# A graph network's second layer computed as (adj h) W1 instead of adj (h W1)

**Trace summary.** How to read it: one execution, slowest core, us unless ns; L and a number is a source line. 1 busy time by engine, 2 the same in 40 slices (tenths; PEclk the granted TensorE clock), 3 DMA queues, 4 the chain that set the end, 5 groups by cost and what they waited for, 6 DMA issues and landing times.

```text
span 1590.2 us, 29256 instructions
## 1 busy us (share of the span) xinstructions
PE 1555.6 (98%) x11172; PEld 1448.8 (91%) x11172; DVE 1047.0 (66%) x2470; ACT 788.8 (50%) x1649; POOL 403.2 (25%) x887
## 2 busy tenths in 40 slices
PE   7999999999999999999999999999999999999999
PEld 6899998999989999899998999989999899998998
DVE  4755957559575586746867478674785738766484
ACT  3643736337363473534635355453654537455371
POOL 6122141222312223132322224122250222502211
PEclk9999999999999999999999999999999999999999
DMA  4210302103121031210311102120121201212021
GB/s 133 75 59 1 107 27 80 54 1 107 40 68 54 1 107 40 67 54 15 93 53 54 54 28 80 54 82 25 41 72 62 94 1 56 66 55 66 1 70 38
DMA packets 54986, 88.92 MB, mean 56 GB/s; under 512 B 3392, under 2 KB 21440, under 8 KB 54848
## 3 DMA queue, kind: packets, MB, share of 16 engines
q1 hardware_dynamic: 52896, 85.86, 16.7%
q10 hardware_dynamic: 1952, 1.19, 0.2%
HBM read 78.65 MB, written 8.39 MB: 55 GB/s over the span
## 4 chain that ended last, share of the span: by engine, by line
PE 68%; DVE 17%; DMA 4%; issue 4%; ACT 4%; POOL 2%; ACTq 0%; DVEq 0%; SPq 0%
PE ps L838 22%; PE ps L840 21%; PE ps L839 21%; DMA adj_in<-adjT_dram 4%; PE ps L850 3%; DVE a_work L718 2%; DVE a_lo L711 2%; DVE a_lo L733 2%; DVE a_work L727 2%; DVE p_lo L703 2%; DVE p_work L699 1%; POOL nmr L347 1%; ACT a_work L507 1%; POOL rstd L345 1%; DVE bn L594 1%
## 5 line engine op out<-in xcount | busy, mean ns | idle before, releaser
L838 PE MATMUL ps<-r_hi,a_hi 128*128 128x256 f32 (+1 forms) x2048 | 587.6, 287 | 5.4 <-DVE x L635 2.3
L839 PE MATMUL ps<-r_lo,a_hi 128*128 128x256 f32 x2048 | 576.6, 282 | 0.0
L840 PE MATMUL ps<-r_hi,a_lo 128*128 128x256 f32 (+1 forms) x2048 | 576.6, 282 | 0.0
L838 PEld LDWEIGHTS ps<-r_hi,a_hi 128*128 128x128 f32 x2048 | 385.7, 188 | 15.8 <-issue 11.6
L839 PEld LDWEIGHTS ps<-r_lo,a_hi 128*128 128x128 f32 x2048 | 387.4, 189 | 3.5
L840 PEld LDWEIGHTS ps<-r_hi,a_lo 128*128 128x128 f32 x2048 | 387.1, 189 | 0.0
L343 POOL TENSOR_SCALAR ve<-mv 128x1 f32<-128x1 f32 x248 | 47.7, 192 | 1071.6 <-DVE mv L596 1064.9
L439 ACT ACTIVATE h<-x,nmr,rstd 128x256 f32<-128x256 f32 x192 | 116.3, 607 | 205.9 <-POOL nmr L347 198.5
L600 DVE TENSOR_TENSOR ht_lo<-ps,ht_hi 128x256 fp32r<-128x256 f32 x256 | 106.9, 418 | 154.9 <-ACT ht_hi L444 154.5
L444 ACT CAST ht_hi<-ps 128x256 fp32r<-128x256 f32 x256 | 94.7, 373 | 139.5 <-PE ps L850 139.4
L838 PE MATMUL ps<-r_hi,p_hi 128*128 128x258 f32 x512 | 149.0, 291 | 11.3 <-DVE p_lo L703 11.2
(11 more groups left out here) (123 smaller groups left out, 3262.2 us busy)
## 6 DMA issues: line engine op xcount, KB each, us to landing
adj_in<-adjT_dram SPq DMA_DIRECT2D x128, 512.0 KB, 3.6
out_dram<-x SPq DMA_DIRECT2D x15, 512.0 KB, 2.9
x_in<-x_dram SPq DMA_DIRECT2D x7, 1024.0 KB, 5.8
x_in<-x_dram SPq DMA_DIRECT2D x4, 256.0 KB, 5.1
w_raw<-w_dram SPq DMA_DIRECT2D x1, 512.0 KB, 11.0
wk_raw<-wk_dram SPq DMA_DIRECT2D x1, 512.0 KB, 12.1
bk_raw<-bk_dram SPq DMA_DIRECT2D x1, 384.0 KB, 11.9
wk_raw<-wk_dram ACTq DMA_DIRECT2D x1, 256.0 KB, 4.0
```

The costliest lines, as they stand in the source:

```text
L838: mm(out, a_hi_, b_hi, start=first, stop=False)
L839: mm(out[:, 0:b_lo.shape[-1]], a_hi_, b_lo, start=False, stop=False)
L840: return mm(out, a_lo_, b_hi, start=False, stop=last)
```

**Starting point.**

| what | value |
|---|---|
| time, median of 3 | 1594.72 us (1594.69 to 1594.92) |
| profiled execution | 1592.01 us, span 1590.2 us |
| TensorE matmul busy | 1555.6 us, 98% of the span |
| VectorE, ScalarE, GpSimd busy | 1047.0, 788.8, 403.2 us |
| granted TensorE clock, mean | 0.999 |
| chain that ended last | PE 68%, VectorE 17%, DMA 4% |
| adjacency load, issue to landing | 3.6 us median, 512 KB |
| reciprocal of the degrees, in the batch read | 0.19 us |

**Reference program.**

```python
h = relu(layernorm(x)); q, k, v = h @ Wq.T + bq, h @ Wk.T + bk, h @ Wv.T + bv
w = adj * exp(q @ k.T);        x = x + (w / sum(w)) @ v
h = relu(layernorm(x));        x = x + (adj @ h) @ W1
h = relu(layernorm(x));        agg = adj @ h / maximum(sum(adj), 1e-6)
x = x + relu(concat(h, agg) @ W2.T)
h = relu(layernorm(x));        T = adj * exp(leaky_relu(sj + si)), rows divided by their sums
x = x + relu(h @ Wk[0] + T @ h @ Wk[1] + T @ T @ h @ Wk[2] + biases)
```

**Patch.** The second layer is taken in the other order. Row blocks of h, not transposed, are split into r_hi and r_lo (`h_split`) and are the left operand against 512 columns of the adjacency; the result, (adj h) transposed, is split again (`at_split`) and is the left operand for W1 (`out1`). No block of this layer is transposed, and nothing of it is left for TensorE inside the softmax stage. The ones column goes with the third layer's sums, and `res2` takes the maximum and the reciprocal of the degrees itself: for blocks 0 to 3 at once, then for each block alone (ENDS_DEG). Banks of the accumulators and the orders of the engines are rewritten for this.

```diff
-BLOCKS_PE = "O4 T0 O5 T1 J0 O6 T2 J1 T3 J2 O7 T4 J3 T5 J4 F0 T6 J5 F1 T7 J6 F2 J7 F3 F4 F5 F6 F7"
-BLOCKS_ACT = "N0 H0 N1 N2 H1 R0 N3 H2 R1 N4 H3 R2 N5 H4 R3 N6 H5 R4 H6 R5 N7 H7 R6 R7"
-BLOCKS_DVE = ("X0 S0 X1 S1 X2 S2 H0 X3 S3 H1 X4 S4 R0 H2 R1 X5 S5 H3 X6 S6 R2 H4 R3 X7 S7 H5 R4 H6 R5 "
-              "H7 R6 R7 Q0")
+BLOCKS_PE = ("a0 a1 a2 a3 b0 b1 b2 b3 c4 c5 c6 c7 d4 d5 d6 d7 e4 e5 e6 e7 P0 f4 P1 f5 P2 f6 P3 T0 f7 T1 J0 T2 "
+             "P4 P5 J1 T3 P6 P7 J2 T4 J3 T5 J4 F0 T6 J5 F1 T7 J6 F2 J7 F3 F4 F5 F6 F7")
+BLOCKS_ACT = ("N4 B4 N5 B5 N6 B6 N7 B7 A0 A1 A2 n0 n1 H0 A3 H1 n2 R0 H2 n3 R1 H3 n4 n5 R2 H4 n6 R3 H5 n7 R4 H6 "
+              "R5 H7 R6 R7")
+BLOCKS_DVE = ("x4 s4 x5 s5 x6 s6 B4 x7 s7 B5 B6 B7 A0 A1 X0 S0 A2 X1 S1 X2 S2 X3 H0 S3 A3 H1 X4 S4 R0 H2 X5 S5 "
+              "R1 H3 X6 S6 X7 S7 R2 H4 R3 H5 R4 H6 R5 H7 R6 R7")
...
-TAIL_PE = "E0 E1 T4 E2 T5 E3 J4 T6 J5 T7 F4 J6 F5 J7 F6 F7"
-TAIL_ACT = "N4 N5 H4 N6 H5 N7 R4 H6 R5 H7 R6 R7"
-TAIL_DVE = "X4 S4 X5 X6 S5 X7 S6 S7 H4 H5 R4 H6 R5 H7 R6 R7"
...
+            def h_split(i, l, j):
+                act.wait_ge(h_done, i * LNS + NB + j + 1)
+                sc.copy(r_hi[1][:, j, 0:D], h[:, (NB + j) % HRING]).then_inc(rhi_done, 1)
+
+            def at_split(i, l, k):
+                c, f = divmod(k, 2)
+                act.wait_ge(at_done, i * 4 + k + 1)
+                sc.copy(ht_hi[:, f, chunk(c)], ps[:, AT_BANK + k]).then_inc(athi_done, 1)
...
-            AFTER = {9: [(norm, 0)], 10: [(norm, 1), (norm, 2)], 11: [(ht, 0)],
-                     12: [(ht, 1), (right, 0), (norm, 3)], 13: [(ht, 2), (right, 1)],
-                     14: [(ht, 3), (right, 2)], 15: [(right, 3)]}
-            steps = {"N": norm, "H": ht, "R": right, "C": lambda i, l, c: si_copy(i, c),
+            AFTER = {10: [(norm, 0)], 11: [(norm, 1), (h_split, 0)], 12: [(norm, 2), (h_split, 1)],
+                     13: [(h_split, 2), (norm, 3)], 14: [(h_split, 3)]}
...
+            def h_split(i, l, j):
+                dve.wait_ge(rhi_done, i * LNS + NB + j + 1)
+                ve_.tensor_tensor(r_lo[1][:, j, 0:D], h[:, (NB + j) % HRING], r_hi[1][:, j, 0:D].bitcast(F32),
+                                  ALU.subtract).then_inc(rlo_done, 1)
+
+            def at_split(i, k):
+                c, f = divmod(k, 2)
+                dve.wait_ge(athi_done, i * 4 + k + 1)
+                ve_.tensor_tensor(ht_lo[:, f, chunk(c)], ps[:, AT_BANK + k], ht_hi[:, f, chunk(c)].bitcast(F32),
+                                  ALU.subtract).then_inc(atlo_done, 1)
+
             def res1(i, j):
 
                 dve.wait_ge(res_done, i * RES + L1 + j + 1)
-                ve_.tensor_scalar(den[:, j:j + 1], ps[:, j % ACCS, D:D + 1], DEG_EPS, None,
-                                  ALU.max).then_inc(den_done, 1)
-                ve_.tensor_tensor(x[:, j], ps[:, j % ACCS, 0:D], x[:, j], ALU.add).then_inc(res_read, 1)
-
-            def divide2(i, _):
-
-                dve.wait_ge(den_done, i * DEN + NB)
-                ve_.reciprocal(rden[:], den[:]).then_inc(rden_done, 1)
+                ve_.tensor_tensor(x[:, j], ps[:, OUT1_BANKS[j % 2], 0:D], x[:, j], ALU.add).then_inc(res_read, 1)
 
             def res2(i, j):
                 dve.wait_ge(res_done, i * RES + L2 + j + 1)
-                if j == 0:
-                    dve.wait_ge(rden_done, i * RDEN + len(ENDS) + 1)
+                if j in ENDS_DEG:
+
+                    k, n = slice(j, ENDS_DEG[j]), list(ENDS_DEG).index(j)
+                    dve.wait_ge(res_done, i * RES + L2 + k.stop)
+                    ve_.tensor_scalar(den[:, k], ps[:, bank_of(k), D], DEG_EPS, None, ALU.max).then_inc(den_done, 1)
+                    dve.wait_ge(den_done, i * DEN + n + 1)
+                    ve_.reciprocal(rden[:, k], den[:, k]).then_inc(rden_done, 1)
+                    dve.wait_ge(rden_done, i * RDEN + len(ENDS) + n + 1)
...
+            def agg1(i, c, f, m):
+
+                if m == 0:
+                    pe.wait_ge(alo_done, i * NV + NV // 2 * (c + 1))
+                pe.wait_ge(rlo_done, i * LNS + NB + m + 1)
+                last = three(ps[:, AT_BANK + 2 * c + f], r_hi[1][:, m, blk(f)], r_lo[1][:, m, blk(f)],
+                             a_hi[:, m, chunk(c)], a_lo[:, m, chunk(c)], m == 0, m == NB - 1)
+                if m == NB - 1:
+                    last.then_inc(at_done, 1)
+
+            def out1(i, j):
+
+                pe.wait_ge(atlo_done, i * 4 + 2 * (j // BPC) + 2)
+                if j >= 2:
+                    pe.wait_ge(res_read, i * RES + L1 + j - 1)
+                elif i == 0:
+                    pe.wait_ge(setup_v, SETUP_V)
+                    pe.wait_ge(setup_p, SETUP_P)
+                for fb in range(FB):
+                    last = three(ps[:, OUT1_BANKS[j % 2], 0:D], ht_hi[:, fb, blk(j)], ht_lo[:, fb, blk(j)],
+                                 w1[0][:, fb], w1[1][:, fb], fb == 0, fb == FB - 1)
+                last.then_inc(res_done, 1)
+
             def agg(i, a, m, j, wait=None):
 
                 k = R_OF[a]
                 n = a + j
-                if m == 0 and n >= ACCS and n - L3A not in range(ACCS):
+                if m == 0 and n - L2 in range(2, ACCS):
+                    pe.wait_ge(rlo_done, i * LNS + 2 * NB + j + 1)
+                elif m == 0 and n - L2 >= ACCS and n - L3A not in range(ACCS):
                     pe.wait_ge(res_read, i * RES + n - ACCS + 1)
-                width = D if a in (L2, L3B) else RW
+                width = D if a == L3B else RW
...
+                    elif what in "ab":
+                        for half in range(2):
+                            agg1(i, "ab".index(what), half, j)
+                    elif what in "cdef":
+                        agg1(i, *divmod("cdef".index(what), 2), j)
+                    elif what == "P":
+                        out1(i, j)
...
-            AFTER = {10: [(tr, 0)], 11: [(tr, 1), (pj, 0)], 12: [(tr, 2), (pj, 1)],
-                     13: [(tr, 3), (pj, 2)], 14: [(pj, 3)]}
...
                     weigh(i, t)
-                    for what, j in AFTER.get(t, ()):
-                        what(i, 1, j)
-                run(i, 1, L0, TAIL_PE)
```

More of the change, by code:

```diff
@@ L46 @@
 LNS = 4 * NB
+TRS = 3 * NB
+TR_LAYER = {0: 0, 2: 1, 3: 2, 4: 3}
 RES = 5 * NB
 ENDS = {0: BPC, BPC: BPC + 1, BPC + 1: NB}
-DEN = NB + len(ENDS)
-RDEN = 2 * len(ENDS) + 1
+ENDS_DEG = {0: BPC, **{j: j + 1 for j in range(BPC, NB)}}
+DEN = len(ENDS_DEG) + len(ENDS)
+RDEN = 2 * len(ENDS) + len(ENDS_DEG)
 L0, L1, L2, L3A, L3B = (NB * k for k in range(5))
-BLOCKS_PE = "O4 T0 O5 T1 J0 O6 T2 J1 T3 J2 O7 T4 J3 T5 J4 F0 T6 J5 F1 T7 J6 F2 J7 F3 F4 F5 F6 F7"
-BLOCKS_ACT = "N0 H0 N1 N2 H1 R0 N3 H2 R1 N4 H3 R2 N5 H4 R3 N6 H5 R4 H6 R5 N7 H7 R6 R7"
-BLOCKS_DVE = ("X0 S0 X1 S1 X2 S2 H0 X3 S3 H1 X4 S4 R0 H2 R1 X5 S5 H3 X6 S6 R2 H4 R3 X7 S7 H5 R4 H6 R5 "
-              "H7 R6 R7 Q0")
+BLOCKS_PE = ("a0 a1 a2 a3 b0 b1 b2 b3 c4 c5 c6 c7 d4 d5 d6 d7 e4 e5 e6 e7 P0 f4 P1 f5 P2 f6 P3 T0 f7 T1 J0 T2 "
[4 more added lines that the diff above has]
+              "R1 H3 X6 S6 X7 S7 R2 H4 R3 H5 R4 H6 R5 H7 R6 R7")
 WEIGHTS_PE = ("O4 T0 O5 T1 J0 O6 T2 J1 I0 T3 J2 T4 I1 O7 J3 I2 T5 I3 G0 J4 G1 T6 J5 I4 T7 J6 G2 I5 J7 "
@@ L206, in gnn_program @@
         si_done, si_read = sem("si_done"), sem("si_read")
+        at_done, athi_done, atlo_done = sem("at_done"), sem("athi_done"), sem("atlo_done")
         leaky_done, e3_done = sem("leaky_done"), sem("e3_done")
@@ L223, in gnn_program, with tr_at @@
         N_QK, N_W, N_W_MORE = 2, 6, 5
+        def tr_at(i, l, j):
+            return i * TRS + TR_LAYER[l] * NB + j
         def tr_bank(l, j):
-            return 7 if j % 2 == 0 or (l == 1 and j < BPC) else 5
+            if l == 2 and j < BPC:
+                return (0, 1)[j % 2]
+            return (7, 5)[j % 2]
         def pj_bank(l, j):
@@ L232, in pj_bank @@
                 return (6, 7)[j % 2]
[L233 to L238, removed]
+            if l == 2 and j < BPC:
+                return (2, 3)[j % 2]
+            return (6, 4)[j % 2]
+        AT_BANK, OUT1_BANKS = 4, (4, 5)
         T_BANKS = (7, 5, 7, 5)
@@ L435, in norm @@
                 act.wait_ge(nmr_done, i * LNS + q)
-                if q > HRING:
-                    act.wait_ge(tr_done, i * LNS + q - HRING)
+                before, k = divmod(q - 1 - HRING, NB)
+                if before == 1:
+                    act.wait_ge(rlo_done, i * LNS + q - HRING)
+                elif before >= 0:
+                    act.wait_ge(tr_done, tr_at(i, before, k) + 1)
                 src = x_in if l in (0, NEXT) else x
@@ L442, in ht @@
             def ht(i, l, j):
-                act.wait_ge(tr_done, i * LNS + l * NB + j + 1)
+                act.wait_ge(tr_done, tr_at(i, l, j) + 1)
                 sc.copy(ht_hi[:, :, blk(j)],
                         ps[:, tr_bank(l, j), 0:D].rearrange("p (a n) -> p a n", a=FB)).then_inc(hthi_done, 1)
+            def h_split(i, l, j):
[5 more added lines that the diff above has]
```

(66 more changed lines are left out.)

**Outcome.** Run time went up by 0.58%.

The changed kernel takes **1602.99 us** (median of 4 runs, 1601.95 to 1603.52) against 1594.7 us: 8.3 us slower, ratio 1.0058 (95% interval 1.0046 to 1.0069). The profiled executions took 1592.01 us before and 1601.95 us after. Beside the experiments the kernel before was measured again: 1595.25 us beside experiments 1, 2, 3 and 5, and 1593.44 us beside 4 and 6. The ratios there are to these two, and a difference between times of different groups is uncertain by 1 to 2 us.

A forecast was written before the change was run, and what follows sets the result against it. TensorE, busy 98% of the span, was taken as the bound. About 1 us a batch gained in two layers against 1.7 us for the division gave 0.6 us worse, 5 us in all: 1599 us, range 1586 to 1611.

The forecast's parts named there:

- The sum: Whole kernel: all gains and losses together make it 0.6 us a batch worse, 5 us in all.
- 1.7 us lost to the division: Third layer: about 1.1 us of TensorE standstill at the bank plus perhaps 0.6 from VectorE, 1.7 us a batch.
- Work removed: TensorE: eight transpose pairs gone, 1.7 us, and wide matmuls for narrow, about 0.4 us; 2.1 us a batch saved.
- The softmax stage gives back less than left it: Softmax stage: 3.7 us a batch of wait-filling work leaves, but the stage shortens by only perhaps 1.6 us.
- a loop of adjacency split, load, product and remainder: Softmax stage: this chain takes about 6.5 us for two tiles, against 5.6 us of TensorE's own work.
- The wait behind the softmax stage: Old tail waited about 1 us; the new second layer starts with 11 us of filler, so 0.7 us gained.
- The two layers together: Softmax stage and second layer: together they gain about 1 us a batch.
- The wait at the used bank: Third layer: first read waits 1.07 us longer for sums, plus two small operations; TensorE stands about 1.1 us.
- VectorE, late for the attention weights too, adds perhaps 0.6: After the third layer's division: VectorE also comes late for the attention weights, costing perhaps 0.6 us a batch.

The follow-up runs named there:

- experiments 1: The changed kernel without the maximum and the reciprocal of the degrees in the third layer: 1580.89 us, ratio 0.9911 to the kernel before.
- 2: The kernel before, with only the ones column and the degree division moved to the third layer: 1614.64 us, ratio 1.0129.
- 3: The changed kernel without the four single divisions of blocks 4 to 7, that of blocks 0 to 3 kept: 1593.58 us, ratio 0.9992 to the kernel before.
- 5: The changed kernel with the second layer's normalisations and splits of h of blocks 0 to 3 one tile later: 1595.58 us, ratio 1.0006 to the kernel before.
- 4: The changed kernel with every block's division by itself, blocks 0 to 3 too: 1594.89 us, ratio 1.0002 to the kernel before.
- 6: The changed kernel with VectorE's adjacency split one tile earlier in its order: 1606.82 us, ratio 1.0081 to the kernel before.

**Why the prediction had the side right and the size short.**

The forecast was 5 us slower (1599 us, range 1586 to 1611); the kernel took 1602.99 us, 8.3 us slower. Three stretches of a batch are meant below: the softmax stretch, from the first score to the last matmul of the softmax weighing; the second-layer stretch, from there to the third layer's first matmul for block 4, which needs an accumulator bank that VectorE has yet to read; and the third-layer stretch, from there to the first attention sum. Lengths of stretches are means over the six middle batches where nothing else is said.

- **Main cause.** The division by the degrees (a maximum and a reciprocal on VectorE), moved to where TensorE waits for what stands behind it. Left out of the changed kernel, it takes the time from 1602.99 to 1580.89 us; added alone to the kernel before, with the second layer as it was, it takes it from 1595.25, measured beside it, to 1614.64 us. The changed kernel with no division at all is 0.9% faster than the kernel before, and the division costs more than that.
- **The sum.** Its terms were 2.1 us a batch of work removed, 2.1 us given back in the softmax stage, 0.7 us gained behind it and 1.7 us lost to the division. That makes 1.0 us a batch worse, 8 us in all; the forecast took the first three together as about 1 us gained, where they give 0.7, and so came to 0.6 and 5 us. Measured by stretches: 1.26 us a batch worse. That the terms come so near is luck in part: the softmax stage gave back 0.8 us less than forecast, the gain behind it was 0.5 us smaller, and the division cost 0.8 us more.
- **Work removed.** Forecast: eight pairs of transposes of 0.21 us, and 0.4 us from wide matmuls, 2.1 us a batch. With the division left out, the softmax and the second-layer stretch were 1.5 us a batch shorter than before, 53.17 + 52.75 against 55.72 + 51.71. In the batch read, TensorE's time without a matmul rose by 0.9 us in the first (55.68 less 54.32 before, 52.85 less 50.58 then) and fell by 0.2 us in the second (51.70 less 51.42, 52.73 less 52.66). So the work fell by about 2.2 us, near the forecast.
- **The softmax stage gives back less than left it.** Forecast: with 3.7 us of work gone it shortens by 1.6, since a loop of adjacency split, load, product and remainder sets the pace at 6.5 us for two tiles. Measured: 2.41 us. The direction held, the reason only in part. With the split one tile earlier VectorE waited for no load, where it had waited 54.7 us, and the stretch stayed at 53.71 us; so the loop alone does not set the pace. TensorE waits 0.85 and 1.08 us ahead of the weighing of tiles 13 and 14 of the sixteen. Behind the first is ScalarE, standing 1.94 us at a normalisation that GpSimd has not prepared, with the next exponential behind it: with the normalisations, and the splits of h that follow them, one tile later the stretch fell from 53.31 to 52.17 us and the time to 1595.58 us, and loads ended 64.1 us of VectorE's waits. The second, about 1 us, stayed; VectorE works without a pause ahead of it, an adjacency split of 1.22 us included, and what would shorten it was not tried.
- **The wait behind the softmax stage.** Forecast: the old second layer waited about 1 us, of which 0.7 would be gained. The kernel before waited 2.3 us there in all eight batches, 0.3 us a batch, and the changed kernel has no such wait. The gain was about 0.2 us.
- **The two layers together.** Forecast: about 1 us a batch gained up to the third layer. Without the wait at the used bank, the measured stretches give 2.41 - (2.24 - 1.06) = 1.2 us.
- **The wait at the used bank.** Forecast: 1.1 us at the third layer's first matmul for block 4, since VectorE's first read, which frees the bank, now waits for three more sums, 1.07 us, and two small operations. Measured 1.06 us in each batch. Division of each of the four blocks by itself took it away (1594.89 us): the waiting for the other sums makes it.
- **The step that failed: "VectorE, late for the attention weights too, adds perhaps 0.6".** TensorE's waits for the attention weights did not grow (2.2 us in eight batches before, 2.3 us after), and the third-layer stretch grew by 1.43 us all the same. The four single divisions of blocks 4 to 7 put a maximum, a reciprocal and their hand-overs, 0.38 us from the first's start to the read, into VectorE's order each time. So VectorE finishes the statistics of block 7 later by 1.43 us, counted from the third layer's first matmul for block 4; GpSimd starts on that block's factors later, ScalarE stands 1.87 us at its normalisation, and the copy of block 5's transpose is behind it in ScalarE's order. TensorE then waits 1.17 us at block 5's projection, well ahead of the attention weights. With these four divisions left out the kernel took 1593.58 us, and the wait was gone. 0.8 us a batch, 6.6 us in all, is the mis-sized term; the larger gain in the softmax stage hid part of it.

**What to carry to other kernels.**

Before an operation is moved to a later stage, look at what its new place stands ahead of: a read that frees an accumulator is worth keeping short, and it should wait for its own block only, as here each block's own division was 8.1 us cheaper than one for blocks 0 to 3 together. When filler is taken out of a stage, see which in-order engine waits for which neighbour in its last tiles, before a loop of loads is made its pace. And cost a repeated small operation by following what its engine hands on: here four short divisions on VectorE reached TensorE through GpSimd and ScalarE, ahead of the work that the forecast had looked at.

**What the runs showed of the hardware.**

- A small VectorE operation costs nearly the same for one column as for four: the maximum of 128x4 took 0.16 us and of 128x1 0.14 to 0.16 us, the reciprocal 0.18 and 0.16 to 0.17 us. In the changed kernel, where each waits for the one before it, 0.18 to 0.22 us passed from the start of one of them to the next start. In the kernel before, where the operation behind the maximum does not need it, that was 0.04 to 0.08 us. "Perfetto Trace Analysis" of the Trainium skill, section "Optimizing Scalar/DVE Operations", has an overhead for each instruction that depends on engine and memory and says that grouping can help if the engine is saturated. The costs agree with the overhead; VectorE is not saturated here (busy 66%), and the grouped division was the slower one, since it had to wait for the last of its inputs.
- A product of 512 columns is hardly cheaper than two of 256: 0.2325 us against 0.236 us before, and in the changed kernel 84 wide matmuls of the second layer in a row start 0.232 us apart, at a granted clock of 1.00.
